# Quantising two activations through int16, and the last ternary weight on VectorE

## The diff under test

Both steps of the quantisation change their types: the first multiplies by 1/scale and writes int16 (the conversion rounds), the second copies int16 to fp16 in place or beside it. The rounding constant's column goes. The three GpSimd passes over `wfin` go too: VectorE makes the mask in the fourth batch of the attention and the two halves of the ternary weight before the reductions of the hidden tiles and after the last quantised tile. The two halves of `tsyn` move to the third batch. Consumers wait for both halves of `tfin`.

```diff
--- before.py
+++ after.py
@@ -161,6 +161,7 @@
         yq = wqkv[:, :, :].rearrange("p k n -> p (k n)")[:, 0:B * S].bitcast(FP16).rearrange("p (k n) -> p k n", k=KD)
         hid = stacks[:, :, :, :].rearrange("p a b n -> p (a b n)").bitcast(F32).rearrange("p (f n) -> p f n", f=FT)
         hq = early[:, :, :].rearrange("p a n -> p (a n)").bitcast(FP16).rearrange("p (f n) -> p f n", f=FT)
+        hq_int = early[:, :, :].rearrange("p a n -> p (a n)").bitcast(I16).rearrange("p (f n) -> p f n", f=FT)
         x1 = xs
         xb2 = sb("xb2", [P, T, D])
         x1b = wsyn[:, :, :].rearrange("p k n -> p (k n)").rearrange("p (t d) -> p t d", t=T)
@@ -175,7 +176,7 @@
         minus = w1s[:, :, :].rearrange("p f d -> p (f d)")
         junk = [early[:, 0, HID // 2 * j:HID // 2 * (j + 1)].bitcast(BF16) for j in range(2)]
         junk_v = yT[:, 0, 0:HID // 2].bitcast(BF16)
-        tmp = w2s[:, 1, :]
+        y_int = w2s[:, 1, :].bitcast(I16).rearrange("p (k n) -> p k n", k=KD)
         fin, fin_g, xh = [late[:, j].rearrange("p (i d) -> p i d", i=2) for j in range(3)]
 
 
@@ -505,13 +505,6 @@
             three_parts(bout3, bo, bsb[:, 0:D])
             pool.tensor_tensor(wq, row[0:B * BLK, ROWS["rms_w"][0]:ROWS["rms_w"][1]],
                                row[0:B * BLK, ROWS["query"][0]:ROWS["query"][1]], ALU.mult).then_inc(bias_ready, 1)
-
-            pool.wait_ge(tern_ready, 2)
-            pool.wait_ge(ld_fin, 16)
-            flat = wfin[:, :, :].rearrange("p f d -> p (f d)")
-            step(pool.tensor_scalar(minus, flat, nth[:, 1:2], 1.0, ALU.is_lt, ALU.mult))
-            step(pool.tensor_scalar(flat, flat, th[:, 1:2], 1.0, ALU.is_gt, ALU.mult))
-            pool.tensor_tensor(flat, flat, minus, ALU.subtract).then_inc(tfin_ready, 1)
 
             for t in range(0, T, 2):
                 pool.wait_ge(f2_scaled, t + 1)
@@ -700,8 +693,7 @@
             act.wait_ge(act_step, 2)
             load_table(ACT.Gelu)
             act.wait_ge(sx_ready, 1)
-            nc.scalar.activation(tmp[:, :], yT[:, 1, :], ACT.Identity, bias=round_col[:, 0:1],
-                                 scale=sx_inv[:, 0:1]).then_inc(y_scaled, 1)
+            nc.scalar.activation(y_int[:, 1, :], yT[:, 1, :], ACT.Copy, scale=sx_inv[:, 0:1]).then_inc(y_scaled, 1)
             act.wait_ge(ld_col, 16)
             for f in range(FT):
                 act.wait_ge(f1_ready, f + 1)
@@ -711,8 +703,7 @@
             act.wait_ge(sx_ready, 2)
             act.wait_ge(gelu_done, FT)
             for f in ACT_F:
-                nc.scalar.activation(hid[:, f, :], hid[:, f, :], ACT.Identity, bias=round_col[:, 0:1],
-                                     scale=sx_inv[:, 1:2]).then_inc(h_scaled, 1)
+                nc.scalar.activation(hq_int[:, f, :], hid[:, f, :], ACT.Copy, scale=sx_inv[:, 1:2]).then_inc(h_scaled, 1)
 
 
             act.wait_ge(act_step, 3)
@@ -721,7 +712,7 @@
             nc.scalar.activation(keys_j, keys, ACT.Square, accum_out=kss[:, :]).then_inc(keys_sq, 1)
             act.wait_ge(score_dif, 1)
             nc.scalar.activation(sexp[:, :, :], sdif[:, :, :], ACT.Exp).then_inc(score_exp, 1)
-            act.wait_ge(tfin_ready, 1)
+            act.wait_ge(tfin_ready, 2)
             nc.scalar.activation(tfin_h, tfin[:, :, :], ACT.Copy).then_inc(tfin_half, 1)
 
             def evac_x2T(b):
@@ -894,13 +885,13 @@
                 dve.tensor_scalar(minus, w[:, :, :].rearrange("p a n -> p (a n)"), nth[:, i:i + 1], None,
                                   ALU.is_lt).then_inc(tern_low, 1)
 
-            def ternary(w, q, i, part=slice(0, 2 * HID)):
+            def ternary(w, q, i, part, ready):
 
                 flat_w = w[:, :, :].rearrange("p a n -> p (a n)")[:, part]
                 flat_q = q[:, :, :].rearrange("p a n -> p (a n)")[:, part]
                 dve.wait_ge(tern_low, i + 1)
                 dve.scalar_tensor_tensor(out=flat_q, in0=flat_w, scalar=th[:, i:i + 1], in1=minus[:, part], op0=ALU.is_gt,
-                                         op1=ALU.subtract).then_inc(tern_ready, 1)
+                                         op1=ALU.subtract).then_inc(ready, 1)
 
             def out_weights():
 
@@ -970,11 +961,16 @@
                 move_oTn(b)
                 if b + 1 < B:
                     move_o(2 * b + 2)
+                if b == 2:
+                    ternary(wsyn, tsyn, 0, slice(0, HID), tern_ready)
                 if b == 3:
-                    ternary(wsyn, tsyn, 0, slice(0, HID))
+                    dve.wait_ge(tern_ready, 2)
+                    ternary_low(wfin, 1)
                 move_y(b)
                 if b + 1 < B:
                     move_wT(b)
+                if b == 2:
+                    ternary(wsyn, tsyn, 0, slice(HID, 2 * HID), tern_ready)
                 if b == 0:
                     quantise(w2s, w2q, w2_scaled)
                 if b == 1:
@@ -994,14 +990,14 @@
             dve.wait_ge(y_moved, B)
             scale_from(ymax[:, :], 0).then_inc(sx_ready, 1)
             dve.wait_ge(sx_ready, 1)
-            step(dve.tensor_scalar(yT[:, 0, :], yT[:, 0, :], sx_inv[:, 0:1], ROUND, ALU.mult, ALU.add))
-            dve.tensor_scalar(yq[:, 0, :], yT[:, 0, :], -ROUND, None, ALU.add).then_inc(yq_ready, 1)
+            step(dve.tensor_scalar(y_int[:, 0, :], yT[:, 0, :], sx_inv[:, 0:1], None, ALU.mult))
+            dve.tensor_copy(yq[:, 0, :], y_int[:, 0, :]).then_inc(yq_ready, 1)
             dve.wait_ge(y_scaled, 1)
-            dve.tensor_scalar(yq[:, 1, :], tmp[:, :], -ROUND, None, ALU.add).then_inc(yq_ready, 1)
+            dve.tensor_copy(yq[:, 1, :], y_int[:, 1, :]).then_inc(yq_ready, 1)
             dve.tensor_scalar(sc1[:, :], s1[:, :], sx[:, 0:1], None, ALU.mult).then_inc(yq_ready, 1)
             dve.wait_ge(s2row_ready, 1)
             dve.tensor_copy(s2row[:, :], bank(5)[:, 0:D]).then_inc(s2row_moved, 1)
-            ternary(wsyn, tsyn, 0, slice(HID, 2 * HID))
+            ternary(wfin, tfin, 1, slice(0, HID), tfin_ready)
             for f in range(FT):
                 dve.wait_ge(gelu_done, f + 1)
                 ins = dve.tensor_reduce(gmax[:, f:f + 1], hid[:, f, :], AX.X, ALU.max, apply_absolute_value=True)
@@ -1017,10 +1013,10 @@
 
                 for cols_ in ([slice(0, 512), slice(512, 1024)] if f == 0 else [slice(0, 1024)]):
                     if f not in ACT_F:
-                        step(dve.tensor_scalar(hid[:, f, cols_], hid[:, f, cols_], sx_inv[:, 1:2], ROUND, ALU.mult,
-                                               ALU.add))
-                    dve.tensor_scalar(hq[:, f, cols_], hid[:, f, cols_], -ROUND, None, ALU.add).then_inc(hq_dve, 1)
+                        step(dve.tensor_scalar(hq_int[:, f, cols_], hid[:, f, cols_], sx_inv[:, 1:2], None, ALU.mult))
+                    dve.tensor_copy(hq[:, f, cols_], hq_int[:, f, cols_]).then_inc(hq_dve, 1)
             step(dve.tensor_scalar(scale2[:, :], s2row[:, :], sx[:, 1:2], None, ALU.mult))
+            ternary(wfin, tfin, 1, slice(HID, 2 * HID), tfin_ready)
             dve.wait_ge(xb2_ready, T)
             for t in range(T):
                 dve.wait_ge(f2_ready, t // TPB + 1)
@@ -1560,7 +1556,7 @@
             synapse(3)
             pe.wait_ge(ln_stats, T)
             keep_warm(36, 7)
-            pe.wait_ge(tfin_ready, 1)
+            pe.wait_ge(tfin_ready, 2)
             pe.wait_ge(tfin_half, 1)
             for b in range(B):
                 if b == B - 1:
```

More of the change, by code:

```diff
@@ L19 @@
 I32 = mybir.dt.int32
+I16 = mybir.dt.int16
 ALU = mybir.AluOpType
@@ L108, in build @@
         table_in = sb("table_in", [P, 1])
-        round_col = sb("round_col", [P, 1])
         block_of = sb("block_of", [P, P // BLK_TOKENS])
@@ L443, in _ @@
                 step(pool.memset(block_of[BLK_TOKENS * j:BLK_TOKENS * (j + 1), j:j + 1], 1.0))
-            pool.memset(round_col[:, :], ROUND)
             for j in range(RANKS):
```

## What the kernel has to compute

```python
def _quant_per_tensor(x):
    scale = jnp.maximum(jnp.max(jnp.abs(x)) / QMAX, EPS)
    q = jnp.clip(jnp.round(x / scale), -QMAX, QMAX).astype(jnp.int8)
    return (q, scale)
...
def _dyn_quant_linear(x, w, b):
    qx, sx = _quant_per_tensor(x)
    qw, sw = _quant_per_channel(w)
    acc = jnp.matmul(qx.astype(jnp.int32), qw.T.astype(jnp.int32))
    return acc.astype(jnp.float32) * (sx * sw) + b
h = _dyn_quant_linear(hidden_state, w1, b1)        # (1024 tokens x 256) -> 1024 features
h = jax.nn.gelu(h, approximate=False)
return _dyn_quant_linear(h, w2, b2)                # 1024 -> 256
...
def ternary_quant(W):
    scale = jnp.mean(jnp.abs(W))
    q = jnp.clip(jnp.round(W / (scale + 1e-08)), -1.0, 1.0) * scale
...
z = x_flat @ ternary_quant(W_syn).T + b_syn
topv, _ = jax.lax.top_k(z, k)
hidden = jnp.where(z >= topv[:, -1:], jax.nn.relu(z), 0.0)
out = hidden @ ternary_quant(W_out).T + b_out
```

## Baseline

| | |
|---|---|
| median of 3 runs | 246.06 us (246.06, 246.06, 243.5) |
| profiled execution | 244.66 us, its span 242.9 us |
| TensorE busy | 200.6 us (83%) |
| VectorE busy | 176.8 us (73%) |
| ScalarE busy | 138.8 us (57%) |
| GpSimd busy | 130.4 us (54%) |
| idle of TensorE before the second feed-forward product | 8.8 us, ended by VectorE (L1022) |
| half of a ternary weight on VectorE (L902) | 1.28 us |
| mask of the other ternary weight on VectorE (L894) | 1.72 us |

### One profiled run, no edit

One profiled execution on the slowest core, in us unless ns is written; L12 is line 12 of the kernel. 1 busy time (PEld: TensorE's weight loads), 2 busy tenths in 40 slices (PEclk: granted clock), 3 DMA queues, 4 the chain that ended last, 5 costly groups with the idle time before them and its releaser, 6 DMA issues.

```text
span 242.9 us, 3894 instructions
## 1 busy us (share of the span) xinstructions
PE 200.6 (83%) x1384; PEld 122.7 (51%) x1384; DVE 176.8 (73%) x384; ACT 138.8 (57%) x210; POOL 130.4 (54%) x193
## 2 busy tenths in 40 slices
PE   6999997978999989787149969669999999579970
PEld 2656665434545555322027926334447858368560
DVE  2378987799676747888997835976949589697553
ACT  4387778997686821495910030369908689570320
POOL 7109667473000799999950429356400486781644
PEclk9999999999999999999957999999999999959997
DMA  5999600000000000000000000000000001000011
GB/s 143 368 366 397 202 4 0 3 0 3 0 3 3 0 3 0 0 0 0 0 3 0 1 0 3 0 0 1 3 1 0 0 0 46 3 23 23 0 43 43
DMA packets 6675, 10.24 MB, mean 42 GB/s; under 512 B 640, under 2 KB 5504, under 8 KB 6528
## 3 DMA queue, kind: packets, MB, share of 16 engines
q1 hardware_dynamic: 6656, 9.99, 11.9%
HBM read 8.94 MB, written 1.05 MB: 41 GB/s over the span
## 4 chain that ended last, share of the span: by engine, by line
PE 59%; DVE 21%; ACT 8%; POOL 5%; issue 4%; DVEq 1%; POOLq 0%; ACTq 0%
PE banks L1541 9%; PE banks L1218 9%; PE banks L1297 5%; PE banks L1423 4%; PE banks L1249 4%; PE banks L1498 4%; PE banks L1520 3%; PE banks L1329 3%; PE banks L1281 3%; ACT stacks L708 2%; POOL wsyn L523 2%; DVE stacks L1020 2%; DVE early L1022 2%; DVE s L870 2%; PE banks L1253 2%
## 5 line engine op out<-in xcount | busy, mean ns | idle before, releaser
L1218 PE MATMUL banks<-ident_h 128*128 128x512 f16 x158 | 41.3, 399 | 3.5 <-DVE ident_h L804 2.2
L651 ACT ACTIVATE probs<-banks,nbound 128x1024 f32<-128x1024 f32 x32 | 34.2, 1115 | 8.2 <-PE banks L1281 7.9
L1218 PEld LDWEIGHTS banks<-ident_h 128*128 128x128 f16 x158 | 15.6, 105 | 19.9 <-issue 3.6
L1541 PE MATMUL banks<-wfin,probs 128*128 128x256 f32 x96 | 23.3, 398 | 0.0
L1541 PEld LDWEIGHTS banks<-wfin,probs 128*128 128x128 f32 x96 | 18.7, 201 | 2.5
L752 ACT ACTIVATE early<-vaug,t 128x1024 bf16<-128x1024 f32 x16 | 18.2, 1138 | 0.6 <-POOL t L548 0.4
L1297 PE MATMUL banks<-probs,vaug 128*32 128x256 f32 x256 | 17.1, 385 | 0.2 <-ACT probs L651 0.2
L1423 PE MATMUL banks<-w2qT,early 128*128 128x256 f16 x64 | 9.9, 335 | 8.8 <-DVE early L1022 8.8
L1249 PE MATMUL banks<-wqkv,xnT 128*128 128x512 f32 x32 | 15.5, 606 | 0.4 <-ACT xnT L617 0.4
L1281 PE MATMUL banks<-stacks 64*128 64x256 f16 x128 | 12.4, 274 | 3.5 <-DVE early L862 2.0
L774 ACT ACTIVATE late<-banks,ne,rs 128x256 f32<-128x256 f32 x7 | 3.9, 562 | 19.7 <-POOL ne L566 19.7
(11 more groups left out here) (220 smaller groups left out, 534.9 us busy)
## 6 DMA issues: line engine op xcount, KB each, us to landing
row<-in_rows SPq DMA_DIRECT2D x1, 1536.0 KB, 11.3
xs<-in_x SPq DMA_DIRECT2D x4, 256.0 KB, 7.8
w1s<-in_w SPq DMA_DIRECT2D x1, 1024.0 KB, 13.3
w2s<-in_w SPq DMA_DIRECT2D x1, 1024.0 KB, 9.9
wsyn<-in_wsyn_t SPq DMA_DIRECT2D x1, 1024.0 KB, 11.5
wfin<-in_wout_t SPq DMA_DIRECT2D x1, 1024.0 KB, 13.8
out_x<-late SPq DMA_DIRECT2D x8, 128.0 KB, 1.7
wqkv<-in_w_qkv SPq DMA_DIRECT2D x1, 768.0 KB, 7.4
```

What stands on the lines that cost most here:

```text
L651: nc.scalar.activation(probs[:, u % 4, :], pairs[u % 2][:, :], ACT.Exp, bias=nbound[:, 0:1], scale=DH ** -0.5 / QK_SCALE ** 2).then_inc(ex ...
L1218: nc.tensor.matmul(bank(bk), ident_h[:, :], ident_h[:, :].unsqueeze(1).broadcast_to([P, 4, P]), start=True, stop=True)
L1541: ins = nc.tensor.matmul(product_bank(t), hT[:, t % 2, P * f:P * f + P], tfin[:, f, :], start=False, stop=(f == FT - 1), skip_group_check= ...
```

## On the chip

Change in run time: -3.8%.

The kernel after took 235.37 us (median of 4 runs, 234.06 to 236.16) against 244.78 us before (4 runs, 243.05 to 246.06): a ratio of 0.9615, with a 95% interval of 0.9525 to 0.9704. The prediction was 234.9 us. The profiled execution took 235.12 us, its span is 233.3 us (242.9 us before).

A forecast was written before the change was run, and what follows sets the result against it. It took ScalarE's five tiles, then VectorE's bias row and half weight before its evacuations, as the next bound. Sum: 245.2 - 10.1 - 0.5 + 0.3 = 234.9 us, range 231.5 to 238.0.

The forecast's parts named there:

- the second layer's product: Second feed-forward layer: TensorE's matmuls wait for the first half tile, ready at about 116.0 us instead of 124.97.
- ScalarE's five tiles: Second feed-forward layer: the next bound, ending at 120.95 us; the last three tiles' 24 matmuls can start near 121.3.
- VectorE's evacuation: Second feed-forward layer: starts at about 122.95 us instead of 133.09, after the bias row and half the last weight.
- the 64 matmuls: Second feed-forward layer: 10.0 us at mean clock 0.71 before; should keep 2.4 GHz and no longer set the end.
- The stage of the quantisation: Second feed-forward layer, quantising hidden values without GpSimd passes: VectorE's evacuations start earlier, 10.1 us saved.
- The first quantisation: Quantisation of the first activation: gives another 0.5 us.
- The added passes in the attention: Attention: two 1.28 us VectorE passes in the third batch and a longer mask, mostly before waits; 0.3 us allowed.
- The mask: VectorE in the attention: 1.72 us in place of 1.28 us, before a wait of 0.9 us.
- the later stages: Kernel stages after those changed: claimed unchanged, with no term in the sum.
- the two small terms: The first activation's quantisation, 0.5 us gained, and the passes added in the attention, 0.3 us lost.
- The rival that fell: Two long VectorE instructions stay slow and added attention passes land on the path: 248.3 us; chance of slower 0.02.

## Looking back

### Why the prediction was right

**The main cause, shown.** The gain comes from taking three long GpSimd passes away from the moment in which VectorE quantises the first hidden tile. Before, VectorE's first scaling and first copy of 512 columns took 5.00 and 4.61 us; after, 0.49 and 0.29 us. From that scaling to VectorE's first evacuation of the second layer it took 17.90 us before and 7.26 us after. With GpSimd passes of the same kind and size added to the finished kernel, for no use, the two instructions took 5.88 and 4.46 us, the stretch took 18.08 us, and the kernel took 246.38 us, against 235.37 us for the finished kernel as it is and 243.34 us for the kernel before in the same sitting as the 246.38. With the int16 form alone the time stayed (244.06 us, ratio 0.9992); with the move of the ternary weights alone it was 235.91 us.

**How VectorE and GpSimd hold each other up.** In the three kernels that have the passes whole (the one before, the one with the int16 form alone, the finished one with useless passes), the scaling ends 0.28 us after the second pass and the copy 0.15 to 0.29 us after the third. With the same passes cut into pieces of 256 columns, the two instructions took 0.50 us each. So it isn't the amount of GpSimd work under way that holds VectorE up. The Trainium skill has a rule for this on the page "SBUF — State Buffer", section "Who interferes with whom": VectorE's second pair of ports is GpSimd's only one, and when a VectorE instruction runs in a mode that uses both pairs, as `tensor_scalar` and copies can, whoever issues first has the shared pair for a whole instruction, while the other is blocked. With the passes whole the traces agree. With the pieces they don't as they stand: two VectorE instructions of 0.50 and 0.47 us started and ended inside one piece (114.90 to 116.54 us), and in the 9.02 us that VectorE worked there without a wait (7.86 us for the same instructions with no GpSimd pass), four pieces were finished, which take 4.5 us undisturbed. GpSimd's spans are the roughest of the profile, and how long a short piece really holds the ports was not measured. The same section says that a `tensor_reduce` never takes part; here the traces agree, since the eight reductions of the hidden tiles took 9.35 us in the kernel before, with a GpSimd pass beside them, and 9.35 us after, without one.

**Term by term.** The prediction said that TensorE would start the second layer's product at about 116.0 us instead of 124.97 (115.47 measured), that ScalarE's five tiles would be the next bound (they are), that VectorE's evacuation would start at 122.95 us (121.77), and that TensorE would keep its clock over the 64 matmuls (1.00 instead of 0.71). The profiled execution after was already 0.68 us ahead at the first scaling (114.51 us against 115.19), which is part of both differences. In the two profiled executions, whose spans are 242.9 and 233.3 us, the 9.6 us between them divide thus:

| stretch | before | after | difference |
|---|---|---|---|
| start to the sum of the last weight (VectorE's code unchanged) | 69.99 | 68.84 | -1.15 |
| to the last maximum of the attention | 25.61 | 26.23 | +0.62 |
| to the first matmul of the first layer | 6.19 | 6.03 | -0.16 |
| to the first scaling of a hidden tile | 13.40 | 13.41 | +0.01 |
| to the first evacuation of the second layer | 17.90 | 7.26 | -10.64 |
| to the last statistics of the norm | 28.09 | 28.08 | -0.01 |
| to the first flag of the sparse layer | 17.27 | 18.93 | +1.66 |
| to the end | 64.45 | 64.52 | +0.07 |

- The stage of the quantisation was put at 10.1 us and gave 10.64 us. Most of the further half microsecond is ScalarE's: the prediction left its five tiles at 5.76 us, and as a copy with int16 out and no bias column they took 5.31 us.
- The first quantisation was put at 0.5 us. The int16 form does give that (6.57 us with the rounding constant and the weights moved, 6.03 us after; 6.19 us before, 5.52 us with the int16 form alone), but in the change only 0.16 us is left: one VectorE copy took 1.15 us beside GpSimd's work there, and 0.51 us with the int16 form alone.
- The added passes in the attention were put at 0.3 us. The same stretch took 26.23, 25.98, 25.66 and 25.65 us in four kernels with them and 25.61 or 25.62 us in three without: 0.03 to 0.62 us. It goes with one of the moved passes, the second half of `tsyn`, which took 1.99, 1.73, 1.27 and 1.42 us in these four, beside varying GpSimd work. The mask, priced at 1.72 us, took 1.28 us.
- The prediction took the later stages as unchanged. They aren't: 1.66 us was given back to TensorE's clock. Before the sparse layer TensorE waits 2.0 us for VectorE in both kernels. The rows of the stretches around it, after and then before (the last number but two is the granted clock):

```profile
149.00:151.90 2.90, 0.99 (x7) 0.56 (x5) 2.66 (x8) 2.31 (x5) 1.33 (x4) 1.00 0.00 0
151.90:155.20 3.30, 3.21 (x10) 1.70 (x11) 0.73 (x3) 3.30 (x6) 2.40 (x6) 0.52 0.01 2
```

```profile
160.30:163.20 2.90, 1.02 (x7) 0.58 (x5) 2.66 (x8) 2.28 (x5) 1.36 (x4) 1.00 0.00 0
163.20:166.50 3.30, 3.18 (x17) 1.73 (x18) 0.74 (x3) 3.30 (x6) 2.38 (x6) 1.00 0.01 2
```

After the same wait the clock was 0.52, close to the lower level of 1.2 GHz, after the change and 1.00 before it: 10 matmuls in 3.3 us against 17.

Which part of the change this goes with is open. In the seven profiled kernels, one execution each, this stretch took 18.93 to 18.95 us in all four with the int16 form (alone, after, and after with either set of useless passes) and 17.26 or 17.27 us in all three with the rounding constant (before, with the weights moved alone, and with the passes in pieces). So it may be a cost of the int16 form, by way of the clock; whether it comes in every execution of such a kernel, and why the clock falls behind this wait in some executions and not in others, was not tried. The kernel with the int16 form alone shows what it costs there: it gains 0.67 us at the first quantisation and 1.36 us at the second (16.54 us against 17.90), and 1.67 us are given back here.

The 1.15 us that the execution after was ahead before any changed code, and this loss of 1.66 us, about cancel, and so do the extra half microsecond of the main stage and the third that each of the two small terms was off; that the forecast landed within 0.5 us of the median is in part luck.

**The rival that fell.** The prediction's way to a slower kernel was that the two instructions were slow for a reason that stays, for instance because they are the first to read a tile that ScalarE has just written (248.3 us). With the passes gone and the rounding-constant form kept, the first scaling, which reads that tile, took 0.49 us.

### What to carry to other kernels

When a short VectorE instruction takes some microseconds in a trace, look at which GpSimd instruction ends when it does; a long GpSimd pass is not free because GpSimd is idle otherwise, and its place has to be chosen by what VectorE does then. Cutting the passes into pieces freed VectorE here but made GpSimd late (it was done 8.2 us later, and the kernel took 248.27 us), so check first what else waits for GpSimd. And in an experiment that adds a load, look at its length in the trace before reading the time.

### What the runs showed of the hardware that I had not expected

- On GpSimd, 128x2048 fp32 by two constants took 1.90 us, the comparison with a threshold per partition, times 1.0, took 7.17 to 7.19 us, and the subtraction of two tensors 4.52 us. Which of the two, the comparison or the operand per partition, makes it slow was not separated.
- In pieces of 256 columns the undisturbed comparison took 1.13 us a piece, 9.02 us for all eight against 7.18 us in one.
- With short pieces, VectorE's instructions grew little (the first scaling 0.50 us in place of 0.49, the first copy 0.50 in place of 0.43, a scaling of 1024 columns 0.88 in place of 0.75), and GpSimd's pieces grew from 1.13 to as much as 2.21 us: GpSimd lost more.
- ScalarE's tile of 1024 columns took 1.06 us as a copy with int16 out and a scale, and 1.15 us as an identity with fp32 out, a scale and a bias column. Which of these differences counts was not separated.
